# Wdd fetched pair by pair through the ring that Wdu uses, with x's transfers between them

## The chip, the cores and the metric

One Trainium2 chip; the kernel runs on one of its cores. The metric is the device time of one execution in microseconds (us), lower is better. TensorE does the products, VectorE the transposes and sums, ScalarE the relu, SyncE issues nearly all DMAs.

## The reference

A conditioned adapter. For each of 16 batches a weight pair is made from a condition vector, then applied to that batch's 512 x 512 block of x:

```python
dWd = ((h_lang @ Wdd.T + bdd) * DELTA_SCALE).reshape(B, BN, D)
dWu = ((h_lang @ Wdu.T + bdu) * DELTA_SCALE).reshape(B, D, BN)
Wd_b = Wd + dWd
Wu_b = Wu + dWu
down = jax.nn.relu(jnp.einsum('bld,bnd->bln', x, Wd_b) + bd)
up = jnp.einsum('bln,bdn->bld', down, Wu_b) + bu
return x + up
```

B = 16, L = D = 512, BN = H = 128, all float32. Wdd and Wdu are 65536 x 128 each, 32 MB apiece; x and the output are 16 MB each. So some 97 MB cross the memory port for little arithmetic.

## The kernel before

**Tiles.** Wdd and Wdu are each cut into 16 "pairs" of 2 MB (128 partitions x 4096 floats). To "generate" a pair, TensorE multiplies it by the transposed condition vectors: eight products in the code, each of which is two MATMUL records in the profile, so a pair is 16 records. VectorE then transposes the 128 x 512 result (line 292) and adds a scaled base, into `neck` for Wdd (line 299) or `wu` for Wdu (line 320). The counter `generated` goes up by one as a pair's products end, `weights_ready` as its sum ends.

**Main products.** x lies as four chunks of 128 of its 512 features (c = 0 to 3) in three groups of batches (6, 6 and 4). `down(first, end, c, n)` (line 220) sums the products of batches first to end-1 over chunks c to c+n-1 into six PSUM banks, two records for each batch and chunk. When all four chunks are in, ScalarE applies the relu. Then `ups` (line 232) makes the output one chunk at a time, four batches between two generated pairs, VectorE adds x in place in `x_sb` (line 327), and stores go out from there.

**Where things lie.** x_sb has room for all of x. Fourteen of the sixteen Wdd pairs come as seven transfers of 4 MB into four slots of x_sb that x does not yet fill (`SLOTS`, `SLOT_OF`); the last two Wdd pairs and all Wdu pairs go through `ring`, three places of 2 MB.

**What sets the order.** Everything is written out by hand. SyncE issues the loads in the order of `loads_and_stores`, and waits before a load until the place it overwrites has been read (a wait on `generated`). SyncE's transfers land in the order in which they were issued. TensorE runs in the order of `products`. Wdu's pair m is loaded once `generated` has reached 16 + m - 2, that is, once pair m-3 has been generated; all output stores of SyncE stand behind the last load. ScalarE's queue carries the small operand, the second base (issued after `generated` is 15), and seven of the eleven stores.

Of the kernel before, what the change touches and what calls it, by code (L numbers as in the profile page):

```python
# [5 lines left out]
BATCH, SEQ, DIM, NECK, COND = 16, 512, 512, 128, 128  # L6
P = 128
# [18 lines left out]
RUN = BATCH // CH_PAIRS  # L26

DEALT = [i * RUN + r for r in range(RUN) for i in range(BATCH // RUN)]

SLOTS = 4  # L30
SLOT_OF = [0, 1, 2, 3, 1, 2, 3]
MAIN_BANKS = 6
DELTA_SCALE = 0.1


def build(nc, wdd, wdu, bases, small, x, out):
    f32 = mybir.dt.float32
    ALU = mybir.AluOpType
    ACT = mybir.ActivationFunctionType
# [1 line left out]
    with ExitStack() as ctx:  # L41
# [13 lines left out]
        ring = sbuf("ring", [P, RING, 2 * TILE])  # L55
# [14 lines left out]
        bases_loaded = sem("bases_loaded")  # L70
        up_bases_loaded = sem("up_bases_loaded")
        small_loaded = sem("small_loaded")
        wdd_loaded = [sem(f"wdd_loaded{n}") for n in range(SLOTS)]
        wdd_end_loaded = [sem(f"wdd_end_loaded{n}") for n in range(2)]
        wdu_loaded = [sem(f"wdu_loaded{n}") for n in range(RING)]
        x_loaded = [[sem(f"x_loaded{g}_{c}") for c in range(DCH)] for g in range(GROUPS)]
        base_made = sem("base_made")
        generated = sem("generated")
# [24 lines left out]
        def wdd_slot(k):
            at = SLOT_OF[k] * 4 * TILE
            return x_sb[:, at:at + 4 * TILE]

        def wdd_cols(p, h, j):
            if p >= PAIRS - 2:
                at = h * TILE + j * BANK
                return ring[:, p - PAIRS + 2, at:at + BANK]  # L110
            at = (SLOT_OF[p // 2] * 4 + p % 2 * 2 + h) * TILE + j * BANK
            return x_sb[:, at:at + BANK]
# [10 lines left out]
        def loads_and_stores(sp):  # L123
            def load_x(g, c, n):

                at = (FIRST[g] * DCH + c * GROUP[g]) * SEQ * P
                size = n * GROUP[g] * SEQ
                sp.dma_start(x_sb[:, at // P:at // P + size],  # L128
                             x[at:at + P * size].rearrange("(p n) -> p n", p=P)).then_inc(x_loaded[g][c], 16)

            def load_wdu(m):
                if m >= RING:

                    sp.wait_ge(generated, PAIRS + m - RING + 1)
                sp.dma_start(ring[:, m % RING, :], wdu[m]).then_inc(wdu_loaded[m % RING], 16)  # L135

            def load_wdd(k):

                at = k * 4 * TILE * P
                sp.dma_start(wdd_slot(k), wdd[at:at + 4 * TILE * P].rearrange("(p n) -> p n", p=P))\  # L140
                    .then_inc(wdd_loaded[SLOT_OF[k]], 16)

            def load_wdd_end(e):

                at = (PAIRS - 2 + e) * 2 * TILE * P
                sp.dma_start(ring[:, e, :], wdd[at:at + 2 * TILE * P].rearrange("(p n) -> p n", p=P))\
                    .then_inc(wdd_end_loaded[e], 16)

            sp.dma_start(raw[:, 0:2, :], bases[0]).then_inc(bases_loaded, 16)  # L149
            for k in range(SLOTS):  # L150
                load_wdd(k)
            for k in range(SLOTS, 6):

                sp.wait_ge(generated, 2 * (k - 3) + 2)
                load_wdd(k)
            load_x(0, 0, 2)
            sp.wait_ge(generated, 8)
            load_wdd(6)

            sp.wait_ge(generated, 10)  # L160
            load_x(0, 2, 1)
            load_wdd_end(0)
            load_wdd_end(1)
            load_x(0, 3, 1)
            sp.wait_ge(generated, 12)
            load_x(1, 0, 1)
            load_x(1, 1, 1)

            sp.wait_ge(generated, PAIRS - 1)
            load_wdu(0)  # L170
            load_x(1, 2, 2)
            sp.wait_ge(generated, PAIRS)
            load_wdu(1)
            load_x(2, 0, 2)
            load_wdu(2)
            load_x(2, 2, 2)
            for m in range(3, PAIRS):
                load_wdu(m)

            store(sp, 0, 2, 0, 4)  # L180
            store(sp, 1, 0, 0, 12)
            store(sp, 1, 1, 0, 12)
            store(sp, 1, 2, 0, 8)

        def products(pe):
            def gen_free(p):
                if p >= 2:

                    pe.wait_ge(gen_turned, p - 1)

            def gen_wdd(p):
                gen_free(p)
                if p >= PAIRS - 2:
                    pe.wait_ge(wdd_end_loaded[p - PAIRS + 2], 16)
                else:
                    pe.wait_ge(wdd_loaded[SLOT_OF[p // 2]], 16 * (p // 2 // SLOTS + 1))
                for h in range(2):
                    for j in range(NQ):
                        last = nc.tensor.matmul(gen_ps[p % 2][QUAD * j:QUAD * j + QUAD, :], cond_t[h],  # L199
                                                wdd_cols(p, h, j), start=(h == 0), stop=(h == 1))  # L200
                last.then_inc(generated, 1)

            def gen_wdu(m):
                gen_free(PAIRS + m)
                pe.wait_ge(wdu_loaded[m % RING], 16 * (m // RING + 1))
                cond = cond_t if m // CH_PAIRS % 2 == 0 else cond_dealt
                for h in range(2):
                    for j in range(NQ):
                        at = h * TILE + j * BANK
                        last = nc.tensor.matmul(gen_ps[m % 2][QUAD * j:QUAD * j + QUAD, :], cond[h],  # L210
                                                ring[:, m % RING, at:at + BANK], start=(h == 0), stop=(h == 1))
# [24 lines left out]
            for p in range(12):  # L236
                gen_wdd(p)

            pe.wait_ge(weights_ready, PAIRS // 2)
            pe.wait_ge(x_loaded[0][0], 16)  # L240
            down(0, 6, 0, 2)
            gen_wdd(12)
            gen_wdd(13)
            pe.wait_ge(weights_ready, 3 * PAIRS // 4)
            pe.wait_ge(x_loaded[0][2], 16)
            down(0, 3, 2, 1)
            gen_wdd(14)
            down(3, 5, 2, 1)
            gen_wdd(15)
            down(5, 6, 2, 1)  # L250
            pe.wait_ge(weights_ready, PAIRS)
            pe.wait_ge(x_loaded[0][3], 16)
            down(0, 6, 3, 1)
            pe.wait_ge(x_loaded[1][0], 16)
            down(6, 12, 0, 1)
            pe.wait_ge(x_loaded[1][1], 16)
            down(6, 12, 1, 1)
            gen_wdu(0)
            pe.wait_ge(x_loaded[1][2], 16)
            down(6, 12, 2, 2)  # L260
            gen_wdu(1)
            pe.wait_ge(x_loaded[2][0], 16)
            down(12, 16, 0, 2)
            gen_wdu(2)
            pe.wait_ge(x_loaded[2][2], 16)
            down(12, 14, 2, 2)
            gen_wdu(3)
            down(14, 16, 2, 2)
            gen_wdu(4)

            for c in range(DCH):

                pe.wait_ge(weights_ready, PAIRS + (c + 1) * CH_PAIRS)
                for i in range(CH_PAIRS):
                    ups(c, i * RUN, (i + 1) * RUN)
                    g = (c + 1) * CH_PAIRS + i + 1
                    if g < PAIRS:
                        gen_wdu(g)

        def weights_and_sums(dve):  # L280
            def make_base(which):
# [143 lines left out]
```

## Time and profile before

| | |
|---|---|
| median of 3 runs | 244.18 us (242.99, 244.18, 244.19) |
| profiled execution | 242.9 us, of which the span shown by the profile is 241.4 us |
| TensorE matmul busy | 188.5 us, 78% |
| VectorE busy | 101.9 us, 42% |
| moved by DMA | 101.89 MB, mean 422 GB/s over the span |

The profiled execution's time is 1.5 us longer than its span. Busy shares are averages over the whole span, and the stages differ: the first half is the fetching and generating of Wdd, the second the products and Wdu.

### The profile page before, as it was taken

How to read it: one execution, taken by the hardware profiler on the slowest of the kernel's cores; microseconds unless marked ns; L12 is line 12 of the kernel's file. 1: busy time of each engine (PE TensorE's matmuls, PEld its weight loads, DVE VectorE, ACT ScalarE, POOL GpSimd, SP SyncE). 2: the span in 40 equal slices, each digit the busy share in tenths (PEclk: the TensorE clock that was granted, in tenths of full speed). 3: DMA queues.
4: the chain of work that ended last, by engine and by line, in shares of the span. 5: the costliest groups of instructions: out<-in, count | busy, mean ns of one | idle time of the engine just before them, and what ended most of it. 6: DMA issues, size and time to landing. Idle time of an engine off the chain costs nothing.

```text
span 241.4 us, 1832 instructions
## 1 busy us (share of the span) xinstructions
PE 188.5 (78%) x768; PEld 71.5 (30%) x768; DVE 101.9 (42%) x130; ACT 12.3 (5%) x17; POOL 0.2 (0%) x4
## 2 busy tenths in 40 slices
PE   0063946709489978799699999999959999997990
PEld 0010211202124322244143433333324443333650
DVE  1005225232250052400201123778766887777880
ACT  0000000000000002240033012000000000000000
POOL 0000000000000000000000000000000000000000
PEclk9998577795769999999999999999999999999996
DMA  7999999999999999999999999999999999999997
GB/s 272 434 434 434 434 434 434 432 434 434 410 459 434 391 426 413 427 441 456 391 434 432 432 429 425 426 418 442 424 432 432 423 429 429 437 432 419 429 418 313
DMA packets 6775, 101.89 MB, mean 422 GB/s; under 512 B 752, under 2 KB 880, under 8 KB 1648
## 3 DMA queue, kind: packets, MB, share of 16 engines
q1 hardware_dynamic: 5472, 93.85, 91.1%
q10 hardware_dynamic: 1296, 7.93, 7.9%
q8 instruction: 6, 0.10, 0.2%
q14 instruction: 1, 0.01, 0.0%
HBM read 85.00 MB, written 16.78 MB: 422 GB/s over the span
## 4 chain that ended last, share of the span: by engine, by line
DMA 50%; PE 46%; issue 1%; DVE 1%; SPq 1%
PE main_ps L232 20%; DMA x_sb<-wdd 19%; DMA ring<-wdd 12%; DMA x_sb<-x 11%; PE main_ps L220 10%; PE gen_ps L210 10%; DMA ring<-wdu 7%; PE gen_ps L199 6%; DVE x_sb L327 0%; DVE wu L320 0%; SPq L140 0%; SPq L149 0%; SPq L135 0%; SPq L128 0%
## 5 line engine op out<-in xcount | busy, mean ns | idle before, releaser
L292 DVE STREAM_TRANSPOSE turned<-gen_ps 128x512 f32<-128x512 f32 x32 | 22.9, 717 | 114.8 <-PE gen_ps L199 65.2
L199 PE MATMUL gen_ps<-x_sb,small_sb 128*32 128x512 f32 x224 | 39.9, 878 | 34.6 <-DMA x_sb<-wdd 34.6
L220 PE MATMUL main_ps<-x_sb,neck 128*128 128x512 f32 x128 | 57.3, 599 | 4.7 <-DMA x_sb<-x 4.7
L232 PE MATMUL main_ps<-neck,wu 128*128 128x512 f32 x128 | 58.9, 607 | 1.5 <-DVE wu L320 1.4
L327 DVE SCALAR_TENSOR_TENSOR x_sb<-main_ps,small_sb,x_sb 128x512 f32<-128x512 f32 x64 | 48.0, 751 | 11.1 <-PE main_ps L232 5.6
L232 PEld LDWEIGHTS main_ps<-neck,wu 128*128 128x128 f32 x128 | 30.0, 243 | 31.1 <-issue 19.8
L220 PEld LDWEIGHTS main_ps<-x_sb,neck 128*128 128x128 f32 x128 | 23.6, 190 | 38.9 <-issue 33.2
L210 PE MATMUL gen_ps<-ring,small_sb 128*32 128x512 f32 x256 | 30.8, 598 | 3.1 <-DMA ring<-wdu 3.1
L199 PEld LDWEIGHTS gen_ps<-x_sb,small_sb 128*32 128x32 f32 x224 | 10.0, 154 | 63.2 <-issue 63.2
L299 DVE SCALAR_TENSOR_TENSOR neck<-turned,base 128x512 f32<-128x512 f32 x16 | 16.4, 1023 | 0.5
L320 DVE SCALAR_TENSOR_TENSOR wu<-turned,base 128x512 f32<-128x512 f32 x16 | 14.2, 890 | 0.1
L210 PEld LDWEIGHTS gen_ps<-ring,small_sb 128*32 128x32 f32 x256 | 6.9, 109 | 24.4 <-issue 24.4
L359 ACT ACTIVATE neck<-main_ps,small_sb 128x512 f32<-128x512 f32 x16 | 11.0, 687 | 45.9 <-PE main_ps L220 45.9
L359 ACT ACT_TABLE_LOAD x1 | 1.3, 1283 | 92.5 <-PE gen_ps L199 92.5
L199 PE MATMUL gen_ps<-ring,small_sb 128*32 128x512 f32 x32 | 3.9, 597 | 2.6 <-DMA ring<-wdd 2.6
L282 DVE SCALAR_TENSOR_TENSOR base<-wu 128x512 f32<-128x512 f32 x2 | 1.4, 692 | 7.4 <-DMA wu<-bases 7.4
L199 PEld LDWEIGHTS gen_ps<-ring,small_sb 128*32 128x32 f32 x32 | 1.0, 109 | 5.3 <-issue 5.3
L415 POOL MEMSET const-bfloat16-1.0<- 128x1 bf16 x1 | 0.1, 101 | 0.0
L415 POOL MEMSET const-uint8-127<- 128x1 uint8 x1 | 0.1, 101 | 0.0
L415 POOL MEMSET const-float32-0.0<- 128x1 f32 x1 | 0.1, 98 | 0.2 <-issue 0.2
L415 POOL MEMSET const-float32-1.0<- 128x1 f32 x1 | 0.1, 98 | 0.0
## 6 DMA issues: line engine op xcount, KB each, us to landing
ring<-wdu SPq DMA_DIRECT2D x16, 2048.0 KB, 15.4
x_sb<-wdd SPq DMA_DIRECT2D x7, 4096.0 KB, 24.2
x_sb<-x SPq DMA_DIRECT2D x2, 3072.0 KB, 28.9
x_sb<-x SPq DMA_DIRECT2D x4, 1536.0 KB, 34.2
out<-x_sb SPq DMA_DIRECT2D x2, 3072.0 KB, 11.9
out<-x_sb ACTq DMA_DIRECT2D x3, 1536.0 KB, 12.4
ring<-wdd SPq DMA_DIRECT2D x2, 2048.0 KB, 30.8
x_sb<-x SPq DMA_DIRECT2D x2, 2048.0 KB, 36.3
```

Of the source, the lines that this page charges most:

```text
L199: last = nc.tensor.matmul(gen_ps[p % 2][QUAD * j:QUAD * j + QUAD, :], cond_t[h], wdd_cols(p, h, j), start=(h == 0), stop=(h == 1))
L210: last = nc.tensor.matmul(gen_ps[m % 2][QUAD * j:QUAD * j + QUAD, :], cond[h], ring[:, m % RING, at:at + BANK], start=(h == 0), stop=(h == 1))
L220: last = nc.tensor.matmul(main_ps[b % MAIN_BANKS][:, :], neck[:, b, k * NECK:(k + 1) * NECK], x_col(k, b), start=(k == 0), stop=(k == DCH ...
L232: nc.tensor.matmul(main_ps[(BATCH + u) % MAIN_BANKS][:, :], wu_of(c, b), neck[:, b, :], start=True, stop=True).then_inc(up_done, 1)
L282: nc.vector.scalar_tensor_tensor(out=base[:, :], in0=raw[:, 2 * which + 1, :], scalar=DELTA_SCALE, in1=raw[:, 2 * which, :], op0=ALU.mult, ...
L292: nc.vector.transpose(turned[p % 2][:, :], gen_ps[p % 2][:, :]).then_inc(gen_turned, 1)
L299: nc.vector.scalar_tensor_tensor(out=neck[:, :, col:col + 2 * PER], in0=delta, scalar=DELTA_SCALE, in1=base[:, col:col + 2 * PER].unsqueeze(1)
L320: nc.vector.scalar_tensor_tensor(out=dst, in0=delta, scalar=DELTA_SCALE, in1=mine, op0=ALU.mult, op1=ALU.add).then_inc(weights_ready, 1)
L327: nc.vector.scalar_tensor_tensor(out=x_col(c, b), in0=main_ps[(BATCH + u) % MAIN_BANKS][:, :], scalar=small_sb[:, BU + c:BU + c + 1], in1= ...
L359: nc.scalar.activation(neck[:, b, :], main_ps[b % MAIN_BANKS][:, :], ACT.Relu, bias=bd_col)\
L415: nc = bacc.Bacc("TRN2", target_bir_lowering=False, num_devices=1, dynamic_dma_scratch_size=1024)
```

## The change

The slots in x_sb are gone. Wdd and Wdu become one array of 32 pairs, `pairs`, and every pair r goes through the ring: place r mod 3, loaded once `generated` is at least r - 2. In SyncE's order x's transfers are five instead of eight, and stand between pairs: group 0 chunks 0 and 1 after the fourth pair, group 0 chunks 2 and 3 after the tenth, group 1 chunks 0 and 1 after the sixteenth (the last of Wdd), then one Wdu pair, group 1 chunks 2 and 3, one Wdu pair, all of group 2 in one 4 MB transfer, and the rest of Wdu. TensorE's order is written anew to fit. VectorE loses a wait on its own counter ahead of each transpose from the third on. Total bytes are the same.

```diff
-            for k in range(SLOTS):
-                load_wdd(k)
-            for k in range(SLOTS, 6):
-                sp.wait_ge(generated, 2 * (k - 3) + 2)
-                load_wdd(k)
...
+            def load_pairs(first, end):
+                for r in range(first, end):
+                    if r >= RING:
+                        sp.wait_ge(generated, r - RING + 1)
+                    sp.dma_start(ring[:, r % RING, :], pairs[r]).then_inc(pair_loaded[r % RING], 16)
...
+            load_pairs(0, 4)
             load_x(0, 0, 2)
+            load_pairs(4, 10)
+            load_x(0, 2, 2)
+            load_pairs(10, 16)
+            load_x(1, 0, 2)
+            load_pairs(16, 17)
             load_x(1, 2, 2)
+            load_pairs(17, 18)
+            load_x(2, 0, 4)
+            load_pairs(18, 32)
...
+            for r in range(0, 6):
+                gen(r)
+            pe.wait_ge(weights_ready, 4)
             pe.wait_ge(x_loaded[0][0], 16)
+            down(0, 6, 0, 1)
+            for r in range(6, 9):
+                gen(r)
+            pe.wait_ge(weights_ready, 8)
+            down(0, 6, 1, 1)
+            for r in range(9, 13):
+                gen(r)
+            pe.wait_ge(weights_ready, 12)
             pe.wait_ge(x_loaded[0][2], 16)
+            down(0, 6, 2, 1)
+            for r in range(13, 16):
+                gen(r)
+            pe.wait_ge(weights_ready, 16)
             down(0, 6, 3, 1)
             pe.wait_ge(x_loaded[1][0], 16)
+            down(6, 12, 0, 2)
+            for r in range(16, 17):
+                gen(r)
             pe.wait_ge(x_loaded[1][2], 16)
             down(6, 12, 2, 2)
+            for r in range(17, 18):
+                gen(r)
             pe.wait_ge(x_loaded[2][0], 16)
+            down(12, 14, 0, 4)
+            for r in range(18, 19):
+                gen(r)
+            down(14, 16, 0, 4)
+            for r in range(19, 21):
+                gen(r)
...
             def turn(p):
                 dve.wait_ge(generated, p + 1)
-                if p >= 2:
-                    dve.wait_ge(weights_ready, p - 1)
```

TensorE's order from the last pairs of Wdd to the first `ups`, before. Here and below x counts the products of the code (eight are one pair; gen_ps is a pair being generated, main_ps<-x_sb,neck a `down`):

```order
L199 MATMUL gen_ps<-ring,small_sb 32x512 x8
L220 MATMUL main_ps<-x_sb,neck 128x512 x19
L210 MATMUL gen_ps<-ring,small_sb 32x512 x8
L220 MATMUL main_ps<-x_sb,neck 128x512 x12
L210 MATMUL gen_ps<-ring,small_sb 32x512 x8
L220 MATMUL main_ps<-x_sb,neck 128x512 x8
L210 MATMUL gen_ps<-ring,small_sb 32x512 x8
L220 MATMUL main_ps<-x_sb,neck 128x512 x4
L210 MATMUL gen_ps<-ring,small_sb 32x512 x8
L220 MATMUL main_ps<-x_sb,neck 128x512 x4
L210 MATMUL gen_ps<-ring,small_sb 32x512 x8
L232 MATMUL main_ps<-neck,wu 128x512 x4
```

The same place in the changed kernel, from the pairs r = 13 to 15:

```order
L154 MATMUL gen_ps<-ring,small_sb 32x512 x24
L164 MATMUL main_ps<-x_sb,neck 128x512 x18
L154 MATMUL gen_ps<-ring,small_sb 32x512 x8
L164 MATMUL main_ps<-x_sb,neck 128x512 x12
L154 MATMUL gen_ps<-ring,small_sb 32x512 x8
L164 MATMUL main_ps<-x_sb,neck 128x512 x8
L154 MATMUL gen_ps<-ring,small_sb 32x512 x8
L164 MATMUL main_ps<-x_sb,neck 128x512 x8
L154 MATMUL gen_ps<-ring,small_sb 32x512 x16
L176 MATMUL main_ps<-neck,wu 128x512 x4
```

Group 2's last eight products now stand in one piece ahead of the fourth Wdu pair (r = 19), where before four of them stood behind it; the two pairs ahead of the first `ups` follow each other.

SyncE's order of loads in the changed kernel, with its waits; before, the seven rows `x_sb<-wdd 128x8192` stood here (128x4096 is a pair, 128x6144 is 3 MB of x, 128x8192 is 4 MB):

```order
L121 DMA wu<-bases 128x1024 [waits barrier_Pool_Activation_PE_DVE_SP_release]
L119 DMA ring<-pairs 128x4096 x3
L119 DMA ring<-pairs 128x4096 [waits generated]
L111 DMA x_sb<-x 128x6144
L119 DMA ring<-pairs 128x4096 [waits generated] x6
L111 DMA x_sb<-x 128x6144
L119 DMA ring<-pairs 128x4096 [waits generated] x6
L111 DMA x_sb<-x 128x6144
L119 DMA ring<-pairs 128x4096 [waits generated]
L111 DMA x_sb<-x 128x6144
L119 DMA ring<-pairs 128x4096 [waits generated]
L111 DMA x_sb<-x 128x8192
```

Behind these rows stand 14 more pairs, each with its wait on `generated`, and then the four stores as before. What moved: each pair of Wdd now has a wait of its own, and the last pair of Wdd comes behind all of x's group 0, not ahead of its last chunk.

## Rows read from the trace of the kernel before

**Rows 1.** The page: span, TensorE's total, and by 40 slices its clock and DMA.

```profile
span 241.4 us, 1832 instructions
PE 188.5 (78%) x768; PEld 71.5 (30%) x768; DVE 101.9 (42%) x130; ACT 12.3 (5%) x17; POOL 0.2 (0%) x4
...
PEclk9998577795769999999999999999999999999996
DMA  7999999999999999999999999999999999999997
```

**Rows 2.** The page: the chain that ended last, by engine.

```profile
DMA 50%; PE 46%; issue 1%; DVE 1%; SPq 1%
```

**Rows 3.** Timeline of TensorE: start us, us, what, [idle before, released by].

```profile
24.11 6.17 PE L199 MATMUL gen_ps<-x_sb,small_sb 128*32 128x512 f32 x32 [3.81 <-DMA x_sb<-wdd]
33.82 6.43 PE L199 MATMUL gen_ps<-x_sb,small_sb 128*32 128x512 f32 x32 [3.54 <-DMA x_sb<-wdd]
43.54 4.99 PE L199 MATMUL gen_ps<-x_sb,small_sb 128*32 128x512 f32 x32 [3.29 <-DMA x_sb<-wdd]
54.64 6.26 PE L199 MATMUL gen_ps<-x_sb,small_sb 128*32 128x512 f32 x32 [6.12 <-DMA x_sb<-wdd]
64.36 6.52 PE L199 MATMUL gen_ps<-x_sb,small_sb 128*32 128x512 f32 x32 [3.46 <-DMA x_sb<-wdd]
71.66 10.54 PE L220 MATMUL main_ps<-x_sb,neck 128*128 128x512 f32 x24 [0.78 <-DMA x_sb<-x]
...
90.09 1.93 PE L199 MATMUL gen_ps<-ring,small_sb 128*32 128x512 f32 x16 [1.55 <-DMA ring<-wdd]
...
94.99 1.93 PE L199 MATMUL gen_ps<-ring,small_sb 128*32 128x512 f32 x16 [1.06 <-DMA ring<-wdd]
...
99.64 15.69 PE L220 MATMUL main_ps<-x_sb,neck 128*128 128x512 f32 x36 [1.67 <-DMA x_sb<-x]
115.26 1.92 PE L210 MATMUL gen_ps<-ring,small_sb 128*32 128x512 f32 x16
```

**Rows 4.** The chain that ended last, in order of time: start us, us, what.

```profile
119.46 10.57 PE main_ps L220 x24
130.02 1.85 PE gen_ps L210 x16
131.88 7.06 PE main_ps L220 x16
...
144.43 1.85 PE gen_ps L210 x16
...
149.91 1.85 PE gen_ps L210 x16
```

**Rows 5.** Timeline of TensorE, the tenth pair of Wdu.

```profile
180.64 1.92 PE L210 MATMUL gen_ps<-ring,small_sb 128*32 128x512 f32 x16 [2.86 <-DMA ring<-wdu]
```

**Rows 6.** Timeline of VectorE: first base, transposes of two pairs, last sum for neck.

```profile
4.54 0.69 DVE L282 SCALAR_TENSOR_TENSOR base<-wu 128x512 f32<-128x512 f32 x1 [4.54 <-DMA wu<-bases]
...
37.51 0.72 DVE L292 STREAM_TRANSPOSE turned<-gen_ps 128x512 f32<-128x512 f32 x1 [5.41 <-PE gen_ps L199]
...
92.07 0.72 DVE L292 STREAM_TRANSPOSE turned<-gen_ps 128x512 f32<-128x512 f32 x1 [4.47 <-PE gen_ps L199]
...
97.72 1.01 DVE L299 SCALAR_TENSOR_TENSOR neck<-turned,base 128x512 f32<-128x512 f32 x1
```

**Rows 7.** Timeline of the issuing queues: first load, load m = 6, last store.

```profile
0.73 0.38 SPq L149 DMA_DIRECT2D wu<-bases  x1
...
146.34 0.33 SPq L135 DMA_DIRECT2D ring<-wdu  x1
...
235.88 0.34 ACTq L121 DMA_DIRECT2D out<-x_sb  x1
```

**Rows 8.** Windows: length, busy us of each engine, clock, DMA share, GB/s.

```profile
71.00:90.00 19.00, 16.88 (x62) 6.49 (x62) 5.10 (x6) 0.00 (x0) 0.00 (x0) 1.00 0.97 414
...
180.00:220.00 40.00, 38.85 (x168) 15.62 (x168) 30.64 (x41) 0.00 (x0) 0.00 (x0) 1.00 1.01 432
```

More of the change, by code:

```diff
@@ L28, with build @@
 DEALT = [i * RUN + r for r in range(RUN) for i in range(BATCH // RUN)]
-SLOTS = 4
-SLOT_OF = [0, 1, 2, 3, 1, 2, 3]
 MAIN_BANKS = 6
 DELTA_SCALE = 0.1
-def build(nc, wdd, wdu, bases, small, x, out):
+def build(nc, pairs, bases, small, x, out):
     f32 = mybir.dt.float32
@@ L72, in build @@
         small_loaded = sem("small_loaded")
-        wdd_loaded = [sem(f"wdd_loaded{n}") for n in range(SLOTS)]
-        wdd_end_loaded = [sem(f"wdd_end_loaded{n}") for n in range(2)]
-        wdu_loaded = [sem(f"wdu_loaded{n}") for n in range(RING)]
+        pair_loaded = [sem(f"pair_loaded{n}") for n in range(RING)]
         x_loaded = [[sem(f"x_loaded{g}_{c}") for c in range(DCH)] for g in range(GROUPS)]
@@ L100, in x_col @@
             return x_at(g, c, b - FIRST[g], 1)
[L103 to L112, printed above, removed]
         def store(eng, c, g, b, n):
@@ L129, in load_x @@
                              x[at:at + P * size].rearrange("(p n) -> p n", p=P)).then_inc(x_loaded[g][c], 16)
[L131 to L147, printed above, removed]
-            sp.dma_start(raw[:, 0:2, :], bases[0]).then_inc(bases_loaded, 16)
-            for k in range(SLOTS):
-                load_wdd(k)
-            for k in range(SLOTS, 6):
-                sp.wait_ge(generated, 2 * (k - 3) + 2)
-                load_wdd(k)
@@ L156, in loads_and_stores @@
-            load_x(0, 0, 2)
[L157 to L170, printed above, removed]
-            load_x(1, 2, 2)
-            sp.wait_ge(generated, PAIRS)
-            load_wdu(1)
@@ L174, in loads_and_stores @@
[L174 to L178, printed above, removed]
+            def load_pairs(first, end):
[3 more added lines that the diff above has]
+                    sp.dma_start(ring[:, r % RING, :], pairs[r]).then_inc(pair_loaded[r % RING], 16)
+            sp.dma_start(raw[:, 0:2, :], bases[0]).then_inc(bases_loaded, 16)
@@ L189, in gen_free, with gen @@
                     pe.wait_ge(gen_turned, p - 1)
[L191 to L206, printed above, removed]
+            def gen(r):
+                gen_free(r)
+                pe.wait_ge(pair_loaded[r % RING], 16 * (r // RING + 1))
+                cond = cond_t if r < PAIRS or (r - PAIRS) // CH_PAIRS % 2 == 0 else cond_dealt
                 for h in range(2):
@@ L209, in gen_wdu @@
                         at = h * TILE + j * BANK
-                        last = nc.tensor.matmul(gen_ps[m % 2][QUAD * j:QUAD * j + QUAD, :], cond[h],
-                                                ring[:, m % RING, at:at + BANK], start=(h == 0), stop=(h == 1))
+                        last = nc.tensor.matmul(gen_ps[r % 2][QUAD * j:QUAD * j + QUAD, :], cond[h],
+                                                ring[:, r % RING, at:at + BANK], start=(h == 0), stop=(h == 1))
                 last.then_inc(generated, 1)
@@ L235, in products @@
             pe.wait_ge(small_loaded, 16)
-            for p in range(12):
-                gen_wdd(p)
-            pe.wait_ge(weights_ready, PAIRS // 2)
+            for r in range(0, 6):
+                gen(r)
+            pe.wait_ge(weights_ready, 4)
             pe.wait_ge(x_loaded[0][0], 16)
[L241 to L244, printed above, removed]
-            pe.wait_ge(x_loaded[0][2], 16)
[L246 to L252, printed above, removed]
+            down(0, 6, 0, 1)
[6 more added lines that the diff above has]
+            pe.wait_ge(weights_ready, 12)
+            pe.wait_ge(x_loaded[0][2], 16)
+            down(0, 6, 2, 1)
+            for r in range(13, 16):
+                gen(r)
+            pe.wait_ge(weights_ready, 16)
             down(0, 6, 3, 1)
             pe.wait_ge(x_loaded[1][0], 16)
[L255 to L258, printed above, removed]
+            down(6, 12, 0, 2)
+            for r in range(16, 17):
+                gen(r)
             pe.wait_ge(x_loaded[1][2], 16)
             down(6, 12, 2, 2)
-            gen_wdu(1)
+            for r in range(17, 18):
+                gen(r)
             pe.wait_ge(x_loaded[2][0], 16)
[L263 to L269, printed above, removed]
+            down(12, 14, 0, 4)
[4 more added lines that the diff above has]
+                gen(r)
             for c in range(DCH):
@@ L277, in products @@
                     if g < PAIRS:
-                        gen_wdu(g)
+                        gen(PAIRS + g)
         def weights_and_sums(dve):
@@ L404 @@
     pieces = [(FIRST[g], GROUP[g], (2, 1, 0, 3), chunks[:, c:c + n])
-              for g, c, n in ((0, 0, 2), (0, 2, 1), (0, 3, 1), (1, 0, 1), (1, 1, 1), (1, 2, 2), (2, 0, 2), (2, 2, 2))]
+              for g, c, n in ((0, 0, 2), (0, 2, 2), (1, 0, 2), (1, 2, 2), (2, 0, 4))]
     arrays = {
-        "wdd": np.concatenate([wdd[t:t + n].transpose(1, 0, 2).ravel()
-                               for t, n in [(4 * k, 4) for k in range(7)] + [(28, 2), (30, 2)]]),
-        "wdu": lay(wdu.reshape(PAIRS, COND, 2 * TILE)),
+        "pairs": np.concatenate([a.reshape(PAIRS, 2, COND, TILE).transpose(0, 2, 1, 3).reshape(PAIRS, COND, 2 * TILE)
+                                 for a in (wdd, wdu.reshape(PAIRS, COND, 2, TILE).transpose(0, 2, 1, 3))]),
         "bases": lay(np.stack([np.concatenate(bases[0:2], axis=1), np.concatenate(bases[2:4], axis=1)]).reshape(2, P, 2, DIM)),
```

## The prediction

> **What bounds the kernel now.** I read the page's slices first, then the chain, then TensorE's timeline. The reader should see in the slices that the DMA engines are at 9 tenths or more in every slice but the first and the last, though TensorE is busy 78% of the span [rows 1]. The chain is split almost evenly, DMA 50% and TensorE 46% [rows 2]. In TensorE's timeline the first half is a string of short bursts, each released by a landing [rows 3]; from 119.46 on the chain runs on TensorE [rows 4], broken once, when the tenth Wdu pair lands late at 180.64 after 2.86 us of idling [rows 5]. From there to the last store, issued at 235.88 [rows 7], TensorE is busy 38.85 of 40 us in the window 180 to 220 while DMA is at 1.01 [rows 8]. So the transfers set the time until 180.6, and afterwards both are full. Bytes do not change. Two things can then move the end: time that the DMA engines need for the same bytes, and time in which they have nothing to do. Work that TensorE does earlier is worth nothing unless a landing comes earlier.
>
> **Part 1: the same bytes in other pieces.** A 4 MB piece of Wdd takes 9.71 or 9.72 us from landing to landing (24.11, 33.82, 43.54) and a 2 MB ring piece 4.90 (90.09 to 94.99) [rows 3], so two ring pieces cost 9.80. Seven 4 MB pieces become fourteen: 7 x 0.08 = +0.56 us. For x the pieces become larger, 3 MB or 4 MB; 3 MB took 7.30 (64.36 to 71.66 [rows 3]), 2.43 us per MB as with 4 MB, so the merged pieces give back at most some 0.1. I take **+0.5 us**, with 0 and +0.7 as bounds, 0 if the 0.08 is only the grain of the two landings.
>
> **Part 2: can the ring keep the DMA queue filled?** Load r is issued after pair r-3 has been generated. With transfers in issue order the queue does not run dry if each load is issued at least a start cost ahead of the previous one's landing. Start cost: the first base, 0.5 MB, was issued at 0.73 [rows 7] and used at 4.54 [rows 6]; 3.8 less the 1.2 that 0.5 MB takes at 2.43 per MB leaves **2.6 us**. In plain Wdd stretches pair r-3's products take 2.0 at the full clock (90.09 to the transpose at 92.07) or 3.7 at the low one (33.82 to 37.51) [rows 3, 6], and the two pairs behind it are 9.8 us of queue: 9.8 - 3.7 - 2.6 = 3.5 us to spare. Six products of `down` in between (12 records, about 5.3 us by the 10.54 for 24 [rows 3]) fit too: pair 6 is generated behind them at 2.0 + 5.3 + 2.0 = 9.3 after pair 5's landing, the load of pair 9 must be issued by 14.7 - 2.6 = 12.1. The other two such places have 3 MB of x in the queue, 7.3 us more. So no stall in the first half at either clock: 0. The removed wait of VectorE is 0 as well, since it stands behind its own earlier sums.
>
> **Part 3: where TensorE starts its long run.** Before, the last pair of Wdd landed at 94.99 and x's last chunk of group 0 at 99.6; `down` could start at 99.64 [rows 3]. By then the queue had delivered the base, all Wdd and all of group 0. Afterwards the same set is delivered, but a pair comes last: it lands at about 99.6 + 0.5 = 100.1. Its products, transpose and sum must follow before the last chunk's `down`: from 94.99 to the end of the sum at 98.73 [rows 3, 6] is 3.75, so `down` starts at 103.9, 4.3 later than before. Group 0's last chunk and group 1's first two are the 36 records that took 15.62 (99.64 to 115.26 [rows 3]): 119.5. Pair 16: 1.9, 121.4. Before, TensorE waited here for x to 119.46; that cover of about 2.3 us now hides part of the 4.3, and 2.0 remain. 24 records, 10.56, and a pair, 1.85 [rows 4]: 133.9 against 131.88.
>
> Then group 2, now a single 4 MB piece. Group 1's second half lands at 119.4 + 0.5 = 119.9, then a pair (4.9) and 4 MB (9.7): 134.5. TensorE waits 0.6 and starts at 134.6. It does 16 records (7.06 [rows 4]), pair 18 (1.85), 16 records (7.06): pair 19 starts at 150.6. Before, pair 19 (m = 3) started at 144.43 [rows 4], because four products stood behind it. From its start to the issue of load 22 (m = 6) is 1.91 (144.43 to 146.34 [rows 4, 7]): issue at **152.5**, 6.2 later than before.
>
> When does the queue run dry? 119.9 plus pair 17, 4 MB of x and pairs 18 to 21: 119.9 + 4.9 + 9.7 + 4 x 4.9 = 154.1. Loads 20 and 21 are issued after pairs 17 and 18, at about 134 and 143.6, more than 2.6 ahead of the landings before them (144.3 and 149.2). Load 22 lands at 152.5 + 2.6 + 4.9 = 160.0; unbroken it would land at 159.0. The queue is empty for **about 0.9 us**. Before, the same load had 119.4 + 34.3 - 2.6 - 146.3 = 4.8 us to spare. Bounds: 0, if a start cost can be shorter next to a running queue, and 2.5, if TensorE is some more late. Load 23 is issued 1.9 later than 22 and has its cover again.
>
> The Trainium skill, DMA: Bandwidth & Descriptors, section Anatomy of one DMA, puts the fixed part of a transfer at some 2.0 us; the base's landing here shows 2.6, and the trace decides. By the page's figure the hole would be 0.3 and the whole change 0.8, as an estimate.
>
> **Is it paid in full?** The tenth Wdu pair made TensorE wait 2.86 and lands behind all of this, so 0.5 + 0.9 = 1.4 later. TensorE reaches it by 149.91 + 1.85 = 151.8 before and 154.5 afterwards, 2.7 later, which the wait there takes up to 0.3 or so short of the new landing. From it on TensorE is busy to the end, so the end moves by the landing's 1.4.
>
> **The sum.** Span 241.4 + 0.5 + 0.9 = 242.8; the profiled execution's 242.9 becomes 244.3, +0.6%. The runs shown of before stand at 243.0, 244.2 and 244.2, the profiled one at 242.9; their median, 244.2, is 1.3 above the profiled one. I add the 1.4 to the mean of the four, 243.6: **245.0 us**. By the median it would be 245.6. A measurement of this kernel tells about 0.5%, 1.2 us, from no change, so the forecast lies just over that edge.
>
> **Rivals.**
> (a) The hole of 0.9 does not appear; only the pieces' 0.5 is paid: span 241.9, about 244.1. For it: 0.9 is the difference of long sums, with about 1 us of error. Against it: the issue of load 22 moves by 6.2 against 4.8 to spare, and 3.6 of the 6.2 come from the order alone. Chance 0.23.
> (b) TensorE's clock is at its low level, 1.2 GHz, when the last pair of Wdd lands. TensorE would idle 4.9 - 2.0 = 2.9 us ahead of it. Idle stretches of 1.06 to 1.67 near 90 to 99 left the clock at 1.00 [rows 1, 3], those of 3.29 to 3.81 ahead of bursts up to 64 went with slices of 0.5 to 0.7 [rows 1, 3]; 2.9 is nearer to the second kind. Price: 3.7 instead of 2.0 for that pair, 1.7; 0.6 of it goes into the wait for group 2, and 1.1 widens the hole to 2.0. Span 243.9, about 246.1; if a neighbouring `down` runs low too, up to 1 us more. Chance 0.27.
> The Trainium skill, TensorE: Matmul & The Clock Gate, section HAM oscillation, says that bursts shorter than the DMA wait behind them each begin at the low clock. The slices before agree for Wdd's first six pieces; by that rule (b) would be the outcome.
> (c) Faster. The piece of Wdd that was used at 54.64 came 11.10 after the one before, not 9.72 [rows 3], so 1.4 us was lost there. If that belongs to the large pieces and the slots, everything up to TensorE's long run comes 1.4 earlier; with the hole closed as in (a), the span is 241.4 - 1.4 + 0.5 = 240.5, about 242.7, -0.4%. It passes the 0.5% edge only if the pieces' 0.5 is absent as well. The idle of 6.12 there shows a late landing, not an idle DMA, and the slices show no dip. Chance 0.06.
> (d) A stall in the first half too, because a `down` at the low clock holds back load 9 by more than the 12.1 allow (3.7 + 2 x 5.3 at worst, then 2.0 to 3.7): 4 to 6 us more, about 249. It needs the low clock through the whole `down`; at 64.36 the clock was back before the `down` at 71.66 was over, since that took 10.54 for 24. Chance 0.06.
> The forecast itself has 0.38.
>
> **Range and chances.** (a) from the lower of before's levels is 243.5, (b) with its extra from the higher is 247.6; below and above lie about 2 in 10. Range 243.4 to 247.5. The forecast's own spread, 1.4 with 0.8 either way, is above 1.2 in about 6 of 10 cases: slower 0.23 + 0.27 + 0.06 = 0.56; same 0.15 + 0.22 = 0.37, with nearly all of (a); faster 0.07, with (c) counted whole and the last 0.01 of (a).
>
> **What would show it.** The first `down` of chunk 3 starts near 103.9, not 99.6. Pair 19 starts near 150.6, load 22 is issued near 152.5, and the DMA row has a dip in the slice at 150 to 156; pair 25 starts near 182. Landings of Wdd pairs come 4.9 apart. The forecast is wrong if the DMA row shows no dip there, if it has dips before 100, or if the last pair of Wdd takes 3.7 us to generate. A time under 243 would mean that DMA moves the same bytes faster in this order, which no row of before shows.

## The result: 1.5% slower

| | before | changed |
|---|---|---|
| median of 4 runs | 244.19 us (242.99 to 245.34) | 247.06 us (246.09 to 248.3) |
| ratio | | 1.0152, 95% interval [1.0114, 1.019] |
| profiled execution | 242.9 us, span 241.4 | 248.3 us, span 246.9 |

The forecast was 245.0 us and +0.6%, a change of 1.4 us. The sign and the place were right, the size was not: 0.0152 x 244 is 3.7 us, with 2.8 to 4.6 by the interval (the two medians of the table lie 2.9 apart). The time itself is inside the stated range. Executions more than 1.5% above the fastest one of their kernel are left out of every ratio here; that holds for two of e9 and for no other. The profiled execution is the slowest of the four, so its 5.4 us above the profiled one before hold more than that.

The page of the changed kernel, to be held against [rows 1, 2]. The third to fifth lines go by 40 slices of 6.17 us: TensorE's clock, the DMA engines' share, GB/s:

```profile
span 246.9 us, 1806 instructions
PE 190.4 (77%) x768; PEld 70.4 (29%) x768; DVE 101.9 (41%) x130; ACT 12.3 (5%) x17; POOL 0.2 (0%) x4
...
PEclk9999555799965799689999999999997999999997
DMA  7999999999999999999999996999999999999995
GB/s 255 430 427 450 418 427 427 430 425 435 421 423 435 430 427 438 408 433 443 419 433 425 430 427 265 374 425 400 425 445 427 419 427 430 409 439 438 410 423 231
...
PE 54%; DMA 40%; DVE 2%; issue 1%; SPq 0%
```

The reader should see one dip, in the slice from 148 to 154 (share 6, 265 GB/s, then 374), where before every inner slice stood at 9. The chain now runs more on TensorE (54% against 46%). Around 100 the clock shows a 6, and one 7 stands near 185.

TensorE in the changed kernel, against [rows 3 to 5]:

```profile
57.74 1.92 PE L154 MATMUL gen_ps<-ring,small_sb 128*32 128x512 f32 x16 [2.96 <-DMA ring<-pairs]
...
99.30 2.70 PE L154 MATMUL gen_ps<-ring,small_sb 128*32 128x512 f32 x16 [2.97 <-DMA ring<-pairs]
103.87 17.33 PE L164 MATMUL main_ps<-x_sb,neck 128*128 128x512 f32 x36 [1.86 <-DVE neck L238]
121.12 1.92 PE L154 MATMUL gen_ps<-ring,small_sb 128*32 128x512 f32 x16
122.98 10.57 PE L164 MATMUL main_ps<-x_sb,neck 128*128 128x512 f32 x24
133.47 1.92 PE L154 MATMUL gen_ps<-ring,small_sb 128*32 128x512 f32 x16
135.33 7.13 PE L164 MATMUL main_ps<-x_sb,neck 128*128 128x512 f32 x16
142.39 1.92 PE L154 MATMUL gen_ps<-ring,small_sb 128*32 128x512 f32 x16
144.25 7.13 PE L164 MATMUL main_ps<-x_sb,neck 128*128 128x512 f32 x16
151.31 3.64 PE L154 MATMUL gen_ps<-ring,small_sb 128*32 128x512 f32 x32
...
184.34 2.40 PE L154 MATMUL gen_ps<-ring,small_sb 128*32 128x512 f32 x16 [2.87 <-DMA ring<-pairs]
186.68 4.87 PE L176 MATMUL main_ps<-neck,wu 128*128 128x512 f32 x8
...
226.21 14.11 PE L176 MATMUL main_ps<-neck,wu 128*128 128x512 f32 x32 [1.44 <-DVE wu L259]
```

The first `down` of chunk 3 starts at 103.87 (103.9 forecast); pair 19 starts at 151.31 (150.6 forecast), and pair 25 at 184.34 (182 forecast). From pair 25 to the last 32 records it is 41.87 us, against 40.3 before (180.64 [rows 5] to 220.96): pair 25 took 2.40 and the eight records behind it 4.87, where 1.92 and 3.7 to 3.8 are usual.

The loads at the hole, by SyncE's timeline. The last line of each piece is the time from issue to landing of the load above it: 21, then 22:

```profile
144.38 0.33 SPq L119 DMA_DIRECT2D ring<-pairs  x1
...
DMA to landing us min/median/max: 9.7/9.7/9.7
...
153.30 0.33 SPq L119 DMA_DIRECT2D ring<-pairs  x1
...
DMA to landing us min/median/max: 8.8/8.8/8.8
```

Load 21 lands at 154.1, to the tenth what was forecast. Load 22 is issued at 153.30 (152.5 forecast) and lands at 162.1 (160.0 forecast). An unbroken queue would have landed it at 159.0: the landing is 3.1 late, not 0.9.

The engines' rate had fallen off two microseconds before load 21 landed. Windows of 1 us (the last number is GB/s):

```profile
151.00:152.00 1.00, 1.00 (x9) 0.29 (x12) 0.00 (x0) 0.58 (x1) 0.00 (x0) 1.00 0.77 328
152.00:153.00 1.00, 1.00 (x12) 0.26 (x8) 0.00 (x0) 0.11 (x1) 0.00 (x0) 1.00 0.16 66
153.00:154.00 1.00, 1.00 (x16) 0.35 (x12) 0.70 (x1) 0.00 (x0) 0.00 (x0) 1.00 0.08 33
154.00:155.00 1.00, 0.95 (x12) 0.04 (x4) 0.97 (x2) 0.00 (x0) 0.00 (x0) 1.00 1.31 246
```

So the hole began at about 152, ahead of the landing at 154.1 and ahead of the issue at 153.30. Over 150 to 160 the rate was 290 GB/s against 429 before, which is 3.2 us of transfer time; over 160 to 170 it was back at 422 against 431.

### The profile page after: what moved, and what is told of

Same layout as the page of the kernel before. It is cut to its first block, busy times and chain, and to the rows that moved or that the text cites. A ratio compares the mean times of both kernels' runs of the same rounds, so it can differ in the third digit from the quotient of the medians.

```text
span 246.9 us, 1806 instructions
## 1 busy us (share of the span) xinstructions
PE 190.4 (77%) x768; PEld 70.4 (29%) x768; DVE 101.9 (41%) x130; ACT 12.3 (5%) x17; POOL 0.2 (0%) x4
## 4 chain that ended last, share of the span: by engine, by line
PE 54%; DMA 40%; DVE 2%; issue 1%; SPq 0%
DMA ring<-pairs 40%; PE main_ps L176 20%; PE main_ps L164 19%; PE gen_ps L154 16%; DVE wu L259 1%; DVE turned L231 1%; DVE neck L238 0%; SPq L119 0%; DVE x_sb L266 0%; SPq L121 0%
## 5 line engine op out<-in xcount | busy, mean ns | idle before, releaser
L154 PE MATMUL gen_ps<-ring,small_sb 128*32 128x512 f32 x512 | 74.1, 704 | 46.3 <-DMA ring<-pairs 46.1
L176 PE MATMUL main_ps<-neck,wu 128*128 128x512 f32 x128 | 60.0, 616 | 1.8 <-DVE wu L259 1.7
L164 PE MATMUL main_ps<-x_sb,neck 128*128 128x512 f32 x128 | 58.6, 613 | 1.9 <-DVE neck L238 1.9
L154 PEld LDWEIGHTS gen_ps<-ring,small_sb 128*32 128x32 f32 x512 | 15.8, 118 | 98.6 <-issue 83.8
L164 PEld LDWEIGHTS main_ps<-x_sb,neck 128*128 128x128 f32 x128 | 24.6, 197 | 37.6 <-issue 33.2
```

Source lines behind the costliest of these rows:

```text
L154: last = nc.tensor.matmul(gen_ps[r % 2][QUAD * j:QUAD * j + QUAD, :], cond[h], ring[:, r % RING, at:at + BANK], start=(h == 0), stop=(h == 1))
L176: nc.tensor.matmul(main_ps[(BATCH + u) % MAIN_BANKS][:, :], wu_of(c, b), neck[:, b, :], start=True, stop=True).then_inc(up_done, 1)
```

## The experiments

Eleven kernels. Each was timed beside the kernel before on one chip; "over before" is the ratio's distance from 1 times 242.9. The last column is the DMA rate in the window 150 to 180 of the profiled execution, 428 GB/s in the kernel before and 377 in the changed one, and in brackets what the shortfall against 428 amounts to in 30 us.

| kernel | median, us | ratio [95%] | over before | 150 to 180 |
|---|---|---|---|---|
| changed | 247.06 | 1.0152 [1.0114, 1.019] | 3.7 | 377 (3.6) |
| e1 pair 19 first | 245.72 | 1.0102 [1.0081, 1.0124] | 2.5 | 395 (2.3) |
| e2 down between | 247.14 | 1.0177 [1.0152, 1.0201] | 4.3 | 382 (3.2) |
| e3 both | 246.3 | 1.0139 [1.0116, 1.0163] | 3.4 | 402 (1.8) |
| e4 before, halves | 243.81 | 1.0036 [1.0017, 1.0055] | 0.9 | 424 (0.3) |
| e5 group 2 as before | 244.25 | 1.0067 [1.0037, 1.0097] | 1.6 | 427 (0.1) |
| e6 chunk 3 last | 247.44 | 1.0179 [1.0144, 1.0215] | 4.3 | 367 (4.3) |
| e7 e5 and e6 | 244.08 | 1.0053 [1.0032, 1.0074] | 1.3 | 428 (0) |
| e8 before, group 2 as changed | 247.01 | 1.0164 [1.0137, 1.0191] | 4.0 | 391 (2.6) |
| e9 before, x in one piece | 245.61 | 1.0066 [1.0036, 1.0096] | 1.6 | 385 (3.0) |
| e10 e9 with filler | 244.77 | 1.0066 [1.0042, 1.009] | 1.6 | 405 (1.6) |
| e11 changed with filler | 246.56 | 1.0153 [1.012, 1.0187] | 3.7 | 386 (2.9) |

**e1: pair 19 ahead of group 2's last products.**

```diff
-            for r in range(18, 19):
+            for r in range(18, 20):
                 gen(r)
             down(14, 16, 0, 4)
-            for r in range(19, 21):
+            for r in range(20, 21):
                 gen(r)
```

> The changed kernel, with pair 19 generated straight after pair 18, ahead of group 2's last eight products instead of behind them. Theory (the hole in the DMA queue at 152 to 155, made by load 22 being issued at 153.3, costs about 3 us): load 22 is issued near 146, the DMA share of 150 to 160 goes from 0.77 back to 1.0, and the time falls by 2.5 to 3.2 us, from 247.1 to about 244.3. Rival 1 (the loss is in the smaller pieces or in the first half): the hole closes but the time stays within 0.5 us of 247.1. Rival 2 (TensorE's late start of its long run is what costs): at most 1 us is gained.

It gained 0.5% of the 1.5%, 1.2 us, less than half of what was expected, and the two intervals overlap a little. TensorE around the place, and load 23, issued behind pair 20, with its time to landing:

```profile
144.93 1.92 PE L154 MATMUL gen_ps<-ring,small_sb 128*32 128x512 f32 x16 [0.90 <-DVE turned L231]
146.79 7.13 PE L164 MATMUL main_ps<-x_sb,neck 128*128 128x512 f32 x16
153.85 1.93 PE L154 MATMUL gen_ps<-ring,small_sb 128*32 128x512 f32 x16
...
155.84 0.33 SPq L119 DMA_DIRECT2D ring<-pairs  x1
...
DMA to landing us min/median/max: 8.5/8.5/8.5
```

Load 22 now went out at 146.9 and the dip at 152 was gone, but pair 20 started at 153.85, 4.0 later than before (149.91 [rows 4]). Load 23 now went out 3.7 us ahead of load 22's landing at 159.5, and load 24 3.0 ahead of load 23's at 164.3, where before it was 6.7 and 6.1. The rate over 150 to 180 was still 395, and over 160 to 170 357. The shortage had moved to the next loads.

**e2: chunk 2's `down` spread over pairs 13 to 15; e3: e1 and e2 together.**

```diff
-            down(0, 6, 2, 1)
-            for r in range(13, 16):
-                gen(r)
+            down(0, 2, 2, 1)
+            gen(13)
+            down(2, 4, 2, 1)
+            gen(14)
+            down(4, 6, 2, 1)
+            gen(15)
```

> The changed kernel, with chunk 2's down of group 0 cut in three pieces of two batches that stand ahead of pairs 13, 14 and 15, so that TensorE idles 1 to 1.5 us ahead of the last pair of Wdd instead of 2.97. Theory (the low clock at 99.9 to 106.8 makes the last pair and the next products 1.7 to 2.5 us late and so widens the hole): the clock stays at 1.00 through 90 to 110, the first down of chunk 3 starts near 103, load 22 is issued 2 us earlier, near 151.3, and the time falls by about 2 us, to 245. Rival (the hole is set by the order alone): load 22 moves but the time stays within 0.5 us of 247.1, or the clock falls all the same.

> Both edits at once: pair 19 ahead of group 2's last products, and chunk 2's down between pairs 13 to 15. Theory: the hole is closed by the first edit alone, so the second adds at most 0.5 us: 243.8 to 244.3. Rival (TensorE's lateness costs by itself): the gains add, 242 to 243, which is faster than the kernel before by up to 1 us.

Neither gained: e2 1.0177 against 1.0152, e3 1.0139 against e1's 1.0102, all with overlapping intervals. TensorE idled only 1.06 us ahead of the last pair of Wdd, and yet the clock dropped just behind it, in the 1.88 us in which VectorE makes the last weights:

```profile
99.37 1.92 PE L154 MATMUL gen_ps<-ring,small_sb 128*32 128x512 f32 x16 [1.06 <-DMA ring<-pairs]
103.17 17.41 PE L164 MATMUL main_ps<-x_sb,neck 128*128 128x512 f32 x36 [1.88 <-DVE neck L241]
```

In e1 the same 36 records took 15.72 behind a wait of 1.87, and in e5 too; up to there both have the changed kernel's order, so its low clock at 99 to 107 is not in every execution. So this edit did not test the clock; e11 does.

**e4: the kernel before with its 4 MB transfers halved.**

```diff
-                at = k * 4 * TILE * P
-                sp.dma_start(wdd_slot(k), wdd[at:at + 4 * TILE * P].rearrange("(p n) -> p n", p=P))\
-                    .then_inc(wdd_loaded[SLOT_OF[k]], 16)
+                for e in range(2):
+                    at = (4 * k + 2 * e) * TILE * P
+                    to = (SLOT_OF[k] * 4 + 2 * e) * TILE
+                    sp.dma_start(x_sb[:, to:to + 2 * TILE], wdd[at:at + 2 * TILE * P].rearrange("(p n) -> p n", p=P))\
+                        .then_inc(wdd_loaded[SLOT_OF[k]], 16)
```

> The kernel before, with each of its seven 4 MB transfers of Wdd cut into two of 2 MB into the same slots, and nothing else changed. The prediction's term: +0.5 us, 244.7. Rival (the 0.08 was the grain of the landings): within 0.2 us of the kernel before, 244.2. In the profile a pair of halves lands 9.8 apart by the first, 9.72 by the second.

0.9 us, interval 0.4 to 1.3: the forecast's +0.5 lies inside, and its upper bound of 0.7 is below the measured 0.9. The landings, against the 9.71 and 9.72 of [rows 3], are 9.79 apart:

```profile
14.82 5.47 PE L201 MATMUL gen_ps<-x_sb,small_sb 128*32 128x512 f32 x32 [14.82 <-DMA x_sb<-wdd]
24.61 5.34 PE L201 MATMUL gen_ps<-x_sb,small_sb 128*32 128x512 f32 x32 [4.32 <-DMA x_sb<-wdd]
34.40 5.92 PE L201 MATMUL gen_ps<-x_sb,small_sb 128*32 128x512 f32 x32 [4.46 <-DMA x_sb<-wdd]
```

**e5: the changed kernel with group 2 as before.**

```diff
-            load_x(2, 0, 4)
-            load_pairs(18, 32)
+            load_x(2, 0, 2)
+            load_pairs(18, 19)
+            load_x(2, 2, 2)
+            load_pairs(19, 32)
...
-            down(12, 14, 0, 4)
-            gen(18)
-            down(14, 16, 0, 4)
-            gen(19)
-            gen(20)
+            down(12, 16, 0, 2)
+            gen(18)
+            down(12, 14, 2, 2)
+            gen(19)
+            down(14, 16, 2, 2)
+            gen(20)
```

> The changed kernel with group 2 treated as in the kernel before: its x in two transfers of 2 MB with a pair between them, and TensorE's order down of chunks 0 and 1, pair 18, two batches of chunks 2 and 3, pair 19, the other two, pair 20. Theory A (the ring is short of one pair's lead from load 22 to load 25, because TensorE reaches pairs 18 to 20 late; 4.0 us late at pair 20, of which 2.5 come from group 2's single piece and 1.5 from the late last pair of Wdd): pair 20 starts near 151.4 instead of 153.85, and the DMA rate in 150 to 180 returns to within 1% of before's: 243.9 to 244.4, that is 1.1 to 1.5 above the kernel before (242.8), of which 0.9 is the smaller pieces. Theory B (the late last pair of Wdd is what matters): no better than 245.5.

As theory A had it: pair 20 at 151.44, the rate back at 427, 244.25 us.

**e6: chunk 3 of group 0 behind the last pair of Wdd, with a wait for it ahead of its `down`; e7: e5 and e6 together.**

```diff
-            load_x(0, 2, 2)
+            load_x(0, 2, 1)
             load_pairs(10, 16)
+            load_x(0, 3, 1)
```

> The changed kernel with x's chunk 3 of group 0 as a transfer of its own behind the last pair of Wdd, as it was before. The last pair then lands about 3.7 us earlier, near 95.6, and the first down of chunk 3 starts near 99.5 instead of 103.9. Theory A: TensorE then only waits longer for group 2's 4 MB, load 22 is still issued at 152, and the time is 246 to 247. Theory B: pair 20 is 4 us earlier and the time falls to 244.

> Both: chunk 3 behind the last pair of Wdd and group 2 as before. What is left of the change is Wdd by pairs through the ring and the first half's order. By both theories the rate in 150 to 180 is before's, and the time that of the halved pieces alone: 243.5 to 244.0, about 0.9 above the kernel before. If a cost of the ring in the first half exists (a stall of the queue there), it is 244.5 or more.

e6 gained nothing, 247.44 (0.4 above the range given), e7 landed 0.1 above its range at 244.08. In e6 `down` of chunk 3 started at 100.22 instead of 103.87, but TensorE then waited 2.03 for the 4 MB, the 16 records behind that wait took 8.83 at a low clock, and pair 19 started at 152.37, later than in the changed kernel. So taking the late start away gained nothing while group 2 waited for one 4 MB piece, and 0.3 once it did not (e5 against e7, intervals overlapping).

**e8: the kernel before with group 2 as in the changed one.** The edit of e5 the other way round.

```diff
-            load_x(2, 0, 2)
+            load_x(2, 0, 4)
             load_wdu(2)
-            load_x(2, 2, 2)
...
-            down(12, 16, 0, 2)
-            gen_wdu(2)
-            pe.wait_ge(x_loaded[2][2], 16)
-            down(12, 14, 2, 2)
-            gen_wdu(3)
-            down(14, 16, 2, 2)
-            gen_wdu(4)
+            down(12, 14, 0, 4)
+            gen_wdu(2)
+            down(14, 16, 0, 4)
+            gen_wdu(3)
+            gen_wdu(4)
```

> The kernel before with only group 2 treated as in the changed one: x's 4 MB in one transfer, two batches with all four chunks, pair 18, two batches, pairs 19 and 20. Theory A: TensorE waits about 2 us for the 4 MB at 132, pair 19 starts 5.6 us later than before and load 22 is issued near 152, so the hole appears in the kernel before too: 1.5 to 2.5 us slower, 244.3 to 245.3. Theory B: within 0.5 us of the kernel before.

4.0 us, as much as the whole change costs (the intervals overlap), and well above the 1.5 to 2.5 expected. TensorE and the windows 150 to 180 and 180 to 220 (the rate stands last) in e8:

```profile
133.94 7.13 PE L219 MATMUL main_ps<-x_sb,neck 128*128 128x512 f32 x16 [2.17 <-DMA x_sb<-x]
...
149.92 3.64 PE L209 MATMUL gen_ps<-ring,small_sb 128*32 128x512 f32 x32
...
182.97 3.42 PE L209 MATMUL gen_ps<-ring,small_sb 128*32 128x512 f32 x16 [2.84 <-DMA ring<-wdu]
...
150.00:180.00 30.00, 29.25 (x136) 10.63 (x136) 21.87 (x30) 0.69 (x1) 0.00 (x0) 1.00 0.96 391
180.00:220.00 40.00, 37.13 (x162) 14.67 (x162) 29.21 (x40) 0.00 (x0) 0.00 (x0) 0.96 1.01 426
```

TensorE waits 2.17 for the single piece, pair 19 starts 5.5 us later than in [rows 4], and pair 25 lands 2.3 late and runs at a low clock.

**e9: the kernel before with the single 4 MB piece, order of products untouched.**

```diff
-            load_x(2, 0, 2)
+            load_x(2, 0, 4)
             load_wdu(2)
-            load_x(2, 2, 2)
```

> The kernel before with group 2's x in one 4 MB transfer, and TensorE's order left as it was. This parts the two halves of the last run of the kernel before (4.0 us slower with both). TensorE waits about 2.2 us for the 4 MB, as there, but pair 19 starts near 146.5 instead of 150 and pair 20 near 152. Theory A1 (it is the pairs' place behind all of group 2's products that empties the queue): load 22 is issued at 148.4, the rate in 150 to 160 stays above 420 GB/s, and the time is within 1 us of the kernel before. Theory A2 (the wait for the single piece is enough): 2 us or more slower.

Between the two theories: ratio 1.0066. By the ratios, of the 4.0 us 1.6 come with the wait for the piece, and 2.4 with the pairs' place behind the products. The split is loose: by the medians (245.61 against 243.15 for the kernel before timed beside it) the wait is worth 2.5. Its times spread from 243.42 to 247.34, more than any other kernel's. The profiled one, 246.44, had a low clock behind the wait:

```profile
134.02 8.83 PE L219 MATMUL main_ps<-x_sb,neck 128*128 128x512 f32 x16 [2.19 <-DMA x_sb<-x]
```

**e10: e9 with TensorE busy in that wait; e11: the changed kernel with TensorE busy in two waits.** The products of `filler` are read by nobody. They are extra work, and nothing is left out. e10 has `filler(18, 2)` ahead of the wait for group 2; e11 has `filler(15, 3)` ahead of pair 15 and `filler(16, 2)` behind it.

```diff
+            def filler(r, n):
+                gen_free(r)
+                for _ in range(n):
+                    nc.tensor.matmul(gen_ps[r % 2][:, :], neck[:, 12, 0:NECK], x_col(0, 0), start=True, stop=True)
```

> The last kernel (the kernel before with group 2's x in one transfer), which took anything from 243.4 to 247.3 us, with two products of TensorE that nobody reads put into its 2.2 us wait for that transfer (about 1.8 us of work, into a generating bank that is free). They delay nothing. Clock theory (its slow executions are those in which the clock falls in that wait, makes the next 16 records take 8.83 instead of 7.06 us, and so starves the ring from load 22 on): the slow half disappears, all times lie between 243.3 and 244.6, median 244.0. Rival (the spread is the transfers' own): spread and median as they were, 245.6.

> The changed kernel with such unread products in two of TensorE's waits: three (2.7 us) ahead of the last pair of Wdd, two (1.8 us) behind it, while VectorE makes the last weights. Clock theory: the clock stays at 1.00 from 90 to 184, the 36 records of down from 103.9 take 15.7 instead of 17.33 us, load 22 is issued near 151.7 instead of 153.3, and the time falls by 1 to 1.7 us, to 245.4 to 246.1; the rest of the hole stays. Rival (the hole is set by the order alone): 247.1 within 0.5.

e10: times from 243.57 to 246.19. The 16 records took 7.13 in its profile, the slowest times are 1.2 lower and the median 0.8, but the ratio is the same, 1.0066, and the spread did not go. The clock in this wait is at most part of e9's spread. What else stands out is how late the loads are issued. Loads 23 and 24, and the window 160 to 170:

```profile
154.01 0.33 SPq L135 DMA_DIRECT2D ring<-wdu  x1
...
DMA to landing us min/median/max: 9.3/9.3/9.3
...
159.49 0.33 SPq L135 DMA_DIRECT2D ring<-wdu  x1
...
160.00:170.00 10.00, 10.00 (x48) 3.31 (x46) 8.13 (x12) 0.00 (x0) 0.00 (x0) 1.00 0.99 355
```

Load 24 went out 3.8 us ahead of load 23's landing at 163.3, more than the 2.6 that the prediction asks for, and yet 355 GB/s moved where the kernel before moved 431.

e11: the 36 records took 15.72 instead of 17.33 and load 22 went out at 152.69 instead of 153.30, but the ratio is 1.0153 against 1.0152:

```profile
101.67 1.98 PE L161 MATMUL gen_ps<-x_sb,neck 128*128 128x512 f32 x4
103.64 15.72 PE L169 MATMUL main_ps<-x_sb,neck 128*128 128x512 f32 x36
...
134.72 7.13 PE L169 MATMUL main_ps<-x_sb,neck 128*128 128x512 f32 x16 [1.16 <-DMA x_sb<-x]
```

Of the 1.6 us that TensorE gained from 103 on, it gave back 1.16 in the wait for the 4 MB piece. The clock at the last pair of Wdd costs nothing that shows, though with five executions the interval still leaves room for most of a microsecond.

## Why the prediction was wrong

**What bounds the kernel**: right as far as the runs show. Kernels near 428 GB/s over 150 to 180 (e4, e5, e7) are 0.9 to 1.6 us over before, those at 405 or less 1.6 to 4.3. Among the latter the rate does not order the times: e9 with 385 is 1.6 over, e3 with 402 is 3.4.

**Part 1, +0.5 for the smaller pieces**: about right, on the low side; 0.9 measured, interval 0.4 to 1.3.

**Part 2, no stall in the first half**: right. The slices before 148 show no dip, and e7, which keeps the whole first half by pairs, is 0.4 over e4, with overlapping intervals. That 0.4 holds VectorE's removed wait too, which was not tried alone.

**Part 3, the late start of TensorE and the hole of 0.9**: the place is right, pairs 19 and load 22 within 0.8 us, load 21's landing to the tenth. The step that failed is the term "start cost 2.6", and with it the size of the hole, 0.9, where 3.1 was measured at load 22's landing.

First, the start cost. The 2.6 us of the first base was taken for every load. Load 22 took 8.8 from issue to landing in the changed kernel, 8.7 in e6 and e8, 8.6 in e11, each time issued when the load before was about to land or just had; less 4.9 for its bytes that is 3.7 to 3.9. The Trainium skill, DMA: Bandwidth & Descriptors, section Anatomy of one DMA, has some 2.0 us as the fixed part of a transfer that GpSimd issues; these loads, issued by SyncE, took almost twice that.

Second, the same 2.6 as the cover that a load needs. By the landings alone a load is in time if it is issued that much ahead of the landing before it. The rates say that it needs more, as the engines run out of bytes before that landing. Cover is the time from a load's issue to the landing of the load before it:

| kernel | cover of 22, 23, 24 | GB/s 150 to 160 | GB/s 160 to 170 |
|---|---|---|---|
| before | 7.3, 6.7, 6.1 | 429 | 431 |
| changed | 0.8, 7.1, 6.1 | 290 | 422 |
| e8 | 1.6, 7.0, 6.1 | 338 | 411 |
| e1 | 7.7, 3.7, 3.0 | 398 | 357 |
| e9 | 3.6, 3.7, 5.2 | 377 | 351 |
| e10 | 5.0, 4.4, 3.8 | 431 | 355 |
| e5 | 6.7, 6.1, 5.6 | 426 | 424 |

Against the kernel before, stretches whose loads all had 5.6 or more lost at most 0.5 us; covers of 3.0 to 3.8, all above 2.6, stand in the stretches that lost 0.7 to 1.9. That cover alone does it isn't shown, since the output's first store also comes later, at 160.0 before and at 162.2 in e10; but in the changed kernel that store comes at 163.5 and, with 6.1 of cover, the stretch lost 0.2.

"Load 23 is issued 1.9 later than 22 and has its cover again" held in the changed kernel: 1.7 later, and landed at 166.9, 4.8 behind load 22. In e1, e9 and e10 the cover is short at load 23 or 24 too. TensorE takes 5.48 us for a pair and four batches of `ups`, the queue 4.9 for a pair, so in e1, e5, e10 and before load 24 has about 0.6 less than load 23.

Third, the issue of load 22 was 0.8 later than forecast. The low clock at 100 to 107 is most of that: in e11, without it, the issue was 0.6 earlier.
Together, 0.8 + 1.3 from start cost above 2.6 make 0.9 into 3.0 of the 3.1 at that landing.

**"The end moves by the landing's 1.4"**: the landing moved by more, and the end of the profiled execution by more than the landing. Pair 25 came 3.7 late, and the clock dropped around it, which the forecast took as unchanged: 1.55 us more between pair 25 and the last records. Behind 220 the rate was 376 GB/s against 390 before. The same drop stands in the profiled executions of e2, e6, e8 and e11 and neither in the other seven experiments nor before. With the changed one these are the five at 3.7 us or more over before; the other seven are at 3.4 or less. So the drop at pair 25 is a rival for part of the 3.7, of e8's 4.0 and of the 2.1 from e5 to the changed kernel. e8 had it in an execution as long as its median, 247.01, and e11 in its fastest, 246.36. Against it: in e6 and e11 the rate behind 220 was 395 and 393 GB/s, no lower than before. No run kept TensorE busy in that wait, so what the drop costs stays open.

**The attribution.** The prediction counted 3.6 of the 6.2 us of load 22's shift to the pairs' order and the rest to TensorE's late start. The runs put most of it on group 2: its single piece and its order alone make the kernel before 4.0 slower, its undoing takes 2.1 out of the changed one, and undoing the late start took out nothing (e6). Why group 2 costs 4.0 in the one kernel and 2.1 in the other stays open; the clock drops, which the profiled executions of both have, don't tell them apart.

**Rivals.** (a), no hole, and (c), faster, fell. (b) named the low clock at the last pair of Wdd. In the profiled execution it came: 2.70 us for the pair instead of 1.92, then 17.33 for the 36 records instead of 15.7. Its time, 246.1 and up to 1 more, is nearer to the measured one than the forecast's, but that is luck: e11, without the low clock there, has the same ratio. The rule that stood beside it, from the Trainium skill, TensorE: Matmul & The Clock Gate, section HAM oscillation, is not met in each burst: the pair at 57.74 took 1.92, the full clock's time, after a wait of 2.96. Nor do the rows of before bear it out as the prediction has it: four of the five bursts of Wdd in [rows 3], of 6.17 to 6.52 us, are longer than the wait behind them. (d) did not occur.

## What to carry to other kernels

A ring that a consumer must free has a cover, the time between a load's issue and the landing of the one before it. Read the cover that is needed from the rate, not from the landings: here stretches whose loads had 5.6 us or more lost at most 0.5, and stretches with 3.0 to 3.8 ran at 351 to 398 GB/s, though the start cost seen at the first transfer was 2.6. Where the consumer's period (5.48 us here) is longer than the transfer's (4.9), the cover shrinks from load to load, so work that moves ahead of a step that frees a place has to be checked against the last of these loads, not the next one alone. Giving group 2 its two pieces and its old order back (2.1 us) was worth more here than the edit of the first half (nothing).

## What the runs showed of the hardware

- The cost of a start differs: 2.6 us above its bytes for the first transfer, 3.7 to 3.9 for load 22 issued as the queue ran out (changed kernel, e6, e8, e11).
- The engines can be idle before the last transfer counts as landed: 66 and 33 GB/s in the two microseconds ahead of load 21's landing at 154.1.
- A queue can lose throughput with no dip in its share: in e1 the DMA share over 150 to 180 was 0.99 and the rate 395 GB/s, against 1.01 and 428 before. GB/s shows it, the busy share doesn't:

```profile
150.00:180.00 30.00, 30.00 (x128) 10.94 (x126) 18.96 (x27) 1.37 (x2) 0.00 (x0) 1.00 0.99 395
```

- Nearly the same wait left the clock alone in one execution and went with a drop in another: the tenth Wdu pair took 1.92 us behind 2.86 us of idling before ([rows 5]), and 2.40, with 4.87 for the eight records behind it, behind 2.87 in the changed kernel. Likewise 36 records took 15.72 us behind 1.87 us in e1, and 17.41 behind 1.88 in e2.
